# A state-space scan's convolution response: its state sum on TensorE during the attention blocks, a channel-inner layout for U, and early scan loads

### What does this kernel compute?

```python
        h = _layernorm(x, norm_gamma, norm_beta)
        uvg = h @ in_w + in_b
        u, v, g = jnp.split(uvg, 3, axis=-1)
        u = jax.nn.silu(_depthwise_conv(u, conv_w, conv_b))
        eA = jnp.exp(-jnp.exp(A_log))

        def step(s, ut):
            s = s * eA[None] + ut[..., None] * B_p[None]
            yt = jnp.sum(s * C_p[None], axis=-1) + ut * D_p[None]
            return (s, yt)
...
        y = y * jax.nn.sigmoid(g) + jax.nn.silu(v)
        y = y @ out_w + out_b
        return residual + y
```

### What was edited?

- K is formed during attention. In the last slots of each of the 8 attention blocks GpSimd writes four pieces of 128 x 512 products t * (-exp(A_log)) into `kx`, with 64 states of two channels on the 128 partitions; in the first slots of the next block ScalarE takes their exponentials. In slot 31 TensorE sums over the states by 16 small matmuls with weights `cbz` (B*C, zero elsewhere), VectorE copies the sum to `kst` and adds D, and SyncE stores it in four parts. Each block gives the response of 32 channels.
- The former response work of the gated stage is gone from GpSimd, ScalarE and VectorE.
- U is laid out as [tile, channel] and no longer as [channel, tile]: its rows are now written contiguously, and the copy `Ug` of the scan reads it with a stride.
- Memory is shared otherwise, so that both `Tt` buffers, `eab` and both `Pm` buffers exist during the gated stage. The first two Toeplitz blocks and decays are loaded, and the first two `Pm` formed, in that stage and no longer after it.
- `w_s2`, `cw_b` and some small tiles now lie in the memory of `kx`, and the two steps called "taps" move from slots 59 and 63 to 43 and 47 of the first block.

```diff
@@ -53,6 +53,9 @@
 KPAD = 2 * P
+KPW = INNER // 2 // B
+KQ = KPW // NC
+KR = 2 * KQ
 NE1, FFN = 8, 512
@@ -105,10 +108,17 @@
-        cw_b = sb("cw_b", [P, TAPS, INNER])
-        bias_rows = sb("bias_rows", [TAPS + 1, INNER])
-        inb3 = sb("inb3", [TAPS, INNER])
-        valid = sb("valid", [TAPS + 1, 3, P])
+        kx = sb("kx", [P, KPW, P])
+        kx_flat = kx[:, :, :].rearrange("p j t -> p (j t)")
+        cw_b = kx_flat[:, 0:TAPS * INNER].rearrange("p (j i) -> p j i", i=INNER)
+        bias_rows = kx_flat[0:TAPS + 1, 3 * INNER:4 * INNER]
+        inb3 = kx_flat[0:TAPS, 4 * INNER:5 * INNER]
+        valid = kx_flat[0:TAPS + 1, 5 * INNER:5 * INNER + 3 * P].rearrange("p (j i) -> p j i", i=P)
+        w_s2 = kx_flat[:, 5 * INNER + 3 * P:5 * INNER + 5 * P].rearrange("p (j i) -> p j i", i=P)
+        cbz = sb("cbz", [P, INNER // 2, KR])
+        kst = sb("kst", [P, KPAD])
+        pos0 = sb("pos0", [P, P])
+        d_k = sb("d_k", [P, B])
         zeros = sb("zeros", [P, 2 * P])
...
@@ -172,7 +181,7 @@
         space[-1] = only_b
-        U = sb("U", [P, INNER, TILES])
+        U = sb("U", [P, TILES, INNER])
         SG = sb("SG", [P, TILES, INNER])
@@ -186,7 +195,15 @@
         xk = sb("xk", [P, TILES, D + 1])
-        Tt0 = sb("Tt0", [P, CG, P])
+
+        space.append(ExitStack())
+        Tt = [sb(f"Tt{n}", [P, CG, P]) for n in range(2)]
+        eab = sb("eab", [P, CG * NST])
+        space.append(ExitStack())
+        xnb = [sb(f"xnb{n}", [P, TPB, D]) for n in range(2)]
+        xT4 = [sb(f"xT4{n}", [P, S]) for n in range(2)]
+        space.pop().close()
+        Pm = [sb(f"Pm{n}", [P, CG, NST]) for n in range(2)]
@@ -196,23 +213,9 @@
         svb = [sb(f"svb{n}", [P, INNER]) for n in range(2)]
-        hold_ab = [sb(f"hold_ab{n}", [P, 2, NST]) for n in range(3)]
-        kpart = sb("kpart", [P, 2, P])
+        space.pop().close()
         space.append(ExitStack())
-        xnb = [sb(f"xnb{n}", [P, TPB, D]) for n in range(2)]
-        xT4 = [sb(f"xT4{n}", [P, S]) for n in range(2)]
-        space.pop().close()
-        kexp = [sb(f"kexp{n}", [P, 2, KB, P]) for n in range(2)]
-        pos0 = sb("pos0", [P, P])
-        krow = sb("krow", [P, 2, KPAD])
-        dp = sb("dp", [P, 2])
-        space.pop().close()
-
-        space.append(ExitStack())
-        Tt = [Tt0, sb("Tt1", [P, CG, P])]
-        eab = sb("eab", [P, CG * NST])
-        Pm = [sb(f"Pm{n}", [P, CG, NST]) for n in range(2)]
         Om = [sb(f"Om{n}", [P, CP, P]) for n in range(2)]
...
@@ -519,25 +514,27 @@
                     load_rows(k, 3)
+                if G == 10:
+                    sp.wait_ge(ea_ready, 1)
+                    sp.dma_start(ea_dram.rearrange("(h p) n -> p h n", p=P),
+                                 kst[:, 0:P].rearrange("p (h n) -> p h n", h=2)).then_inc(ea_stored, 16)
+                if 0 <= k - 1 < B and l == 33:
+                    w = k - 1
+                    sp.wait_ge(kst_step, w + 1)
+                    for g in range(NC):
+                        i0 = 2 * KPW * w + KR * g
+                        sp.dma_start(k_dram[i0:i0 + KR, :], kst[BLK * g:BLK * g + KR, :]).then_inc(k_stored, 16)
                 if 0 <= k < B:
...
             sp.wait_ge(xs_zero, N_ZERO * 16)
-            for to, of in K_LOADS:
-                sp.dma_start(to, of).then_inc(k_loaded, 16)
-
-            sp.wait_ge(ea_ready, 1)
-            sp.dma_start(ea_dram.rearrange("(h p) n -> p h n", p=P), hold_ab[0][:, :, :]).then_inc(ea_stored, 16)
-
             sp.wait_ge(poolB, N_POOLB)
...
                          spare[:, :, None], allow_slow_non_contiguous=True).then_inc(slots_init, 16)
-            sp.wait_ge(krow_ready, 2)
-            sp.dma_start(k_dram.rearrange("(h p) k -> p h k", p=P), krow[:, :, :]).then_inc(k_stored, 16)
-
-            sp.wait_ge(k_stored, 16)
+            sp.wait_ge(k_stored, 16 * NC * B)
+            sp.wait_ge(ea_stored, 16)
@@ -557,11 +554,6 @@
             toeplitz(0, 0, True)
-            sp.wait_ge(ea_stored, 16)
-            sp.wait_ge(sv_done, TILES)
-            sp.wait_ge(u_done, TILES)
-            sp.wait_ge(sig_ready, 3 * TILES)
-            sp.wait_ge(vg_psum, TILES)
             decay_rates(0)
...
@@ -655,6 +650,17 @@
                 pool.tensor_tensor(w_cv[:, :, :], w_cv[:, :, :], cw_b[:, :, :], ALU.mult).then_inc(pool1, 1)
+
+            def response_arguments(w, j):
+                if j == 0:
+                    if w == 0:
+                        pool.wait_ge(ms_filled, filled("taps", 1))
+                    else:
+                        pool.wait_ge(ms_filled, filled("K", w - 1))
+                a = KPW * w + KQ * j
+                pool.tensor_tensor(kx[:, KQ * j:KQ * j + KQ, :], pos0[:, None, :].to_broadcast([P, KQ, P]),
+                                   nea_pair[:, a:a + KQ][:, :, None].to_broadcast([P, KQ, P]),
+                                   ALU.mult).then_inc(kx_arg, 1)
@@ -759,16 +765,18 @@
                     reorder(k + 1, 1, (47, 51, 54).index(l))
+                if now and l in (56, 58, 60, 62):
+                    response_arguments(k, (56, 58, 60, 62).index(l))
                 if G == -WIN + 50:
                     layer1_constants()
+                if G == 20:
+                    pool.wait_ge(ea_stored, 16)
+                    pool.memset(kst[:, :], 0.0).then_inc(kst_zero, 1)
...
             pool.wait_ge(xs_zero, N_ZERO * 16)
-            pool.memset(krow[:, :, :], 0.0).then_inc(poolB, 1)
-            pool.iota(pos0[:, :], [[1, P]], base=0, channel_multiplier=0,
-                      allow_small_or_imprecise_dtypes=True).then_inc(poolB, 1)
             pool.iota(eidx[:, :, :], [[0, TILES], [1, NE1]], base=0, channel_multiplier=0,
@@ -800,46 +808,11 @@
                                    ALU.mult).then_inc(z_ready, 1)
-            def distances(b, m, first):
-
-                if not first:
-                    pool.wait_ge(kred_done, b - 1)
-                    settle(pool)
-                pool.tensor_tensor(kexp[m][:, :, :, :], pos0[:, None, None, :].to_broadcast([P, 2, KB, P]),
-                                   hold_ab[0][:, :, bass.ds(KB * b, KB)][:, :, :, None].to_broadcast([P, 2, KB, P]),
-                                   ALU.mult).then_inc(karg_ready, 1)
-
-            def weigh(b, m):
-
-                pool.wait_ge(kexp_ready, b + 1)
-                settle(pool)
-                pool.tensor_tensor(kexp[m][:, :, :, :], kexp[m][:, :, :, :],
-                                   hold_ab[1][:, :, bass.ds(KB * b, KB)][:, :, :, None].to_broadcast([P, 2, KB, P]),
-                                   ALU.mult).then_inc(kweighed, 1)
-                pool.wait_ge(kweighed, b + 1)
-                settle(pool)
-                pool.tensor_tensor(kexp[m][:, :, 0:KB // 2, :], kexp[m][:, :, 0:KB // 2, :],
-                                   kexp[m][:, :, KB // 2:KB, :], ALU.add).then_inc(kmul_ready, 1)
             for m in range(2):
                 norm_rows(m, m, True)
-            pool.wait_ge(poolB, N_POOLB)
-            pool.wait_ge(ea_ready, 1)
-            pool.wait_ge(cb_ready, 1)
-            pool.wait_ge(lgt_psum, B)
-            distances(0, 0, True)
-            distances(1, 1, True)
-            weigh(0, 0)
-            for b in range(2):
-                norm_rows(b + 2, b, False)
-                weigh(b + 1, 1 - b)
-                distances(b + 2, b, False)
-            with pool.Fori(1, B // 2 - 1) as b2:
+            with pool.Fori(1, B // 2) as b2:
                 for m in range(2):
-                    b = 2 * b2 + m
-                    norm_rows(b + 2, m, False)
-                    weigh(b + 1, 1 - m)
-                    distances(b + 2, m, False)
-            weigh(B - 1, 1)
+                    norm_rows(2 * b2 + m, m, False)
@@ -994,6 +967,18 @@
                     mm.then_inc(ms_filled, 1)
+                if was and l == 31:
+                    w = k - 1
+                    pe.wait_ge(ms_emptied, filled("K", w) - 1)
+                    pe.wait_ge(kx_exp, NC * w + NC)
+                    if w == 0:
+                        pe.wait_ge(cbz_ready, 2 * KQ)
+                    for q in range(KQ):
+                        for g in range(NC):
+                            j = KQ * g + q
+                            mm = pe.matmul(MS[BLK * g:BLK * g + KR, 0:P], cbz[:, KPW * w + j, :], kx[:, j, :],
+                                           start=(q == 0), stop=(q == KQ - 1), skip_group_check=True)
+                    mm.then_inc(ms_filled, 1)
                 if was and l == 43:
...
@@ -1336,6 +1321,12 @@
                     act.activation(a128[:, :], nea_pair[:, :], ACT.Exp, scale=float(P)).then_inc(a128_ready, 1)
+                    act.activation(kst[:, 0:P], kst[:, 0:P], ACT.Exp).then_inc(ea_ready, 1)
+                if was and l in (0, 2, 4, 6):
+                    j = l // 2
+                    act.wait_ge(kx_arg, NC * (k - 1) + j + 1)
+                    x = kx[:, KQ * j:KQ * j + KQ, :]
```

(123 more changed lines are left out.)

### What did one profiled run look like?

How to read it: one execution, slowest core, us unless ns; L and a number is a source line. 1 busy time by engine, 2 the same in 40 slices (tenths; PEclk the granted TensorE clock), 3 DMA queues, 4 the chain that set the end, 5 groups by cost and what they waited for, 6 DMA issues and landing times.

```text
span 1067.9 us, 18356 instructions
## 1 busy us (share of the span) xinstructions
PE 815.6 (76%) x6570; PEld 420.1 (39%) x6570; DVE 682.8 (64%) x1263; ACT 549.5 (51%) x1067; POOL 542.0 (51%) x621
## 2 busy tenths in 40 slices
PE   0248998889898988998889974875477576889890
PEld 0113333333333332333333321853354355767680
DVE  6647656756866768677677732488899654434338
ACT  1212646646665656556566574253457444566452
POOL 1737647639558486594765300483475760212223
PEclk9998889989999999999999995586798867999995
DMA  7583954946838658487395100000000587887232
GB/s 199 111 195 129 189 127 146 200 108 147 199 118 183 171 142 197 100 190 189 124 205 130 51 1 10 1 1 0 1 0 0 156 228 182 233 240 218 82 94 79
DMA packets 125676, 135.44 MB, mean 127 GB/s; under 512 B 23177, under 2 KB 111138, under 8 KB 123938
## 3 DMA queue, kind: packets, MB, share of 16 engines
q1 hardware_dynamic: 114082, 96.45, 38.4%
q10 hardware_dynamic: 9472, 33.82, 10.0%
q0 software_dynamic: 2048, 4.21, 1.1%
HBM read 97.79 MB, written 36.27 MB: 126 GB/s over the span
## 4 chain that ended last, share of the span: by engine, by line
PE 40%; DVE 25%; issue 12%; POOL 11%; DMA 7%; ACT 3%; SPq 1%; DVEq 0%; ACTq 0%; POOLq 0%
PE AV L935 8%; PE MX L900 8%; DVE nmax L1595 7%; DMA Tt<-k_scratch 4%; PE FF L925 4%; POOL xs_scratch L847 3%; POOL xg L712 3%; DVE U L1828 2%; PE MX L1184 2%; DVE OT L1601 2%; POOL qs L669 2%; PE MX L1246 1%; DVE KT L1554 1%; PE MB L944 1%; PE MA L1176 1%
## 5 line engine op out<-in xcount | busy, mean ns | idle before, releaser
L1595 DVE TENSOR_REDUCE nmax<-MX 128x1 f32<-128x512 f32 x512 | 333.1, 682 | 171.1 <-PE MX L900 169.6
L1309 ACT ACTIVATE E<-EX 128x512 f32<-128x512 f32 x512 | 293.7, 598 | 194.4 <-PE EX L911 190.1
L900 PE MATMUL MX<-KT,QT 48*128 48x512 bf16 x512 | 195.1, 419 | 58.0 <-DVE nmax L1595 37.0
L911 PE MATMUL EX<-QT,KT 51*128 51x512 bf16 x512 | 195.1, 418 | 6.3 <-ACT E L1309 6.0
L712 POOL TENSOR_TENSOR xg<-xg,xnT 128x512 f32<-128x512 f32 x128 | 163.1, 1289 | 19.8 <-DMA xg<-gate_scratch 19.8
L900 PEld LDWEIGHTS MX<-KT,QT 48*128 48x128 bf16 x512 | 63.9, 145 | 217.8 <-DVE nmax L1595 161.6
L925 PE MATMUL FF<-xg,w_r 64*128 64x512 f32 x256 | 137.2, 616 | 11.4 <-POOL xg L712 11.4
L935 PE MATMUL AV<-E,vp 128*32 128x512 f32 x1024 | 140.7, 622 | 0.7 <-ACT E L1309 0.7
L926 PE MATMUL MA<-xg,w_r 64*128 64x512 f32 x256 | 137.9, 619 | 0.0
L863 POOL DMA_INDIRECT moe_scratch<-route_buf,row_to x32 | 31.1, 972 | 109.8 <-DVE route_buf L1898 102.5
L1083 PE MATMUL MX<-w_cv,hR 128*128 128x256 f32 x192 | 56.9, 440 | 38.6 <-DVE vgb L1824 38.6
(11 more groups left out here) (285 smaller groups left out, 1451.6 us busy)
## 6 DMA issues: line engine op xcount, KB each, us to landing
xg<-gate_scratch ACTq DMA_DIRECT2D x64, 512.0 KB, 4.3
Tt<-k_scratch SPq DMA_DIRECT2D x16, 1024.0 KB, 8.3
qk_scratch<-parts SPq DMA_DIRECT2D x32, 384.0 KB, 6.5
QT<-qk_scratch SPq DMA_DIRECT2D x16, 768.0 KB, 8.7
KT<-qk_scratch SPq DMA_DIRECT2D x16, 768.0 KB, 11.0
qk_scratch<-parts SPq DMA_DIRECT2D x32, 256.0 KB, 6.5
eab<-ea_scratch SPq DMA_DIRECT2D x16, 512.0 KB, 5.0
qk_scratch<-parts SPq DMA_DIRECT2D x32, 128.0 KB, 6.9
```

Of the source, the lines that this page charges most:

```text
L900: pe.matmul(MX[n % 2][:, :], fixed(QT, 0, NROW, t, h, c), moving(KT, 0, NROW, t, h), start=True, stop=True).then_inc(mx_psum, 1)
L911: pe.matmul(EX[n % 2][:, :], fixed(KT, HALF, AROW, t, h, c), moving(QT, HALF, AROW, t, h), start=True, stop=True).then_inc(ex_psum, 1)
L1309: act.activation(E[:, a % 2, h, :], EX[n % 2][:, :], ACT.Exp, scale=float(HD) ** -0.5).then_inc(e_ready, 1)
L1595: dve.tensor_reduce(nmax[t % 2][:, :, :].rearrange("p h c -> p (h c)")[:, u:u + 1], MX[G % 2][:, :], AX.X, ALU.max, negate=True).then_inc( ...
```

### What were the times without the change?

| | |
|---|---|
| time, median of 3 runs | 1066.55 us (1065.09 to 1074.03) |
| the profiled execution | 1070.1 us, its span 1067.9 us |
| PE / PEld busy | 815.6 us (76%) / 420.1 us (39%) |
| DVE busy | 682.8 us (64%) |
| ACT busy | 549.5 us (51%) |
| POOL busy | 542.0 us (51%) |
| granted TensorE clock, mean | 0.906 |
| chain that ended last | PE 40%, DVE 25%, issue 12%, POOL 11%, DMA 7%, ACT 3% |
| attention blocks, roughly | 25 to 640 us |
| gated stage | 697 to 845 us |
| scan with all experts woven in | from about 888 us |

### What did the forecast say?

The prediction took a chain through three engines as the bound, with VectorE pacing the gated stage and GpSimd's late scatters behind it. Full loop 59 us earlier, attention 11 us dearer: 1066.5 - 59 + 11 = 1018.5 us, range 1000 to 1042.

### What happened to the run time?

Run time went down by 5.3%.

The changed kernel takes 1010.68 us (1008.62 to 1016.82), beside 1068.12 us for the kernel before on the same chip: ratio 0.9465, 95% interval 0.9406 to 0.9525. That is 57 us less, inside the range given. The profiled execution has a span of 1009.4 us at a mean granted clock of 0.929.

A forecast was written before the change was run, and what follows sets the result against it.

The forecast's parts named there:

- The stage would go from VectorE's bound to TensorE's: Gated stage: TensorE becomes the limit, 12 us a batch instead of VectorE's 16.5; stage ends near 809 us instead of 845.
- The scatters would move inside the stage: GpSimd's scatters, free at about 765 us, take 40 + 5.5 us and land near 811 us, inside the gated stage.
- Fifteen to twenty microseconds from the stage's end to the full loop: After the gated stage: first four groups need some 15 us for two more blocks; full loop starts near 828 us.
- Attention would pay 11 us: Attention blocks: new work costs 1.3 us a block, 10 us in all, plus 1 us for spreading the weights.
- The sum: Whole kernel: full loop 59 us earlier, attention 11 us dearer, 1066.5 - 59 + 11 = 1018.5 us.
- The other way out: Attention: no new work fits gaps, 9.1 us a block, 73 us in all, kernel 1080 us; slower by over 1% 0.02.

### Why was the prediction right?

The prediction had the kernel take 1018.5 us, in a range of 1000 to 1042. It takes 1010.7 us, 5.3% less than before. The mechanism held: the gated stage went from VectorE's pace to TensorE's, the scatters moved inside it, and attention paid a small price. Three terms were mis-sized. That the total is only 8 us off is partly luck, as their errors had different signs. "Full loop" below is the scan loop with the experts' work woven in.

**The main cause.** In the gated stage of layer 1, where TensorE convolves 32 tiles and VectorE adds biases and forms U and SV, GpSimd formed the scan's convolution response with products of 128 x 2048. They held back VectorE's products of two SBUF operands, whose 0.41 us became up to 4.0 us, and steps of the routing beside them, and so made TensorE wait for free buffers and for the routing. With products of the old size put back into the changed kernel (its early loads undone as well), with no other engine given work for them, the stage went from 91 to 138 us, the first expert work came 47 us later, and the ratio to the kernel before rose from 0.954 to 0.991. VectorE's own reductions were the small part: with them put back alone the stage grew from 93 to 102 us and the ratio was 0.9505 instead of 0.9465. The stage was 149 us long before the change, 56 us more than now; 47 and 8 us make up nearly all of it. The division is not exact, as the products put back wait for no exponentials and come more densely than they did.

**The stage would go from VectorE's bound to TensorE's: right, mis-sized.** The prediction took 12 us a batch, from TensorE's 51.6 busy us for four batches. It is 9.95 us (the fourth to seventh batch start on TensorE at 756.8, 766.7, 776.7 and 786.6 us). Two things were wrong with 51.6 / 4. The stretch from 768 to 834 us held more than four batches, by its matmuls on L1083 18 tiles, which makes 11.5 us a batch:

```profile
L1083 PE MATMUL MX<-w_cv,hR 128*128 128x256 f32 x108 | 30.7, 426 | 14.4 <-DVE vgb L1824 14.4
```

And it was broken by waits and had a granted clock of 0.92; the mean of these matmuls is 426 ns there and 379 ns in the kernel after. At the full clock a tile takes 1.29 + 0.86 us. A busy time counted while the engine waits and its clock falls is not its bound once the waits are gone. The first two batches, with the routing, took 33 us up to their last SV and not the 40 us that were forecast, the other six 60 us and not 72. So the stage took 93 us instead of the 112 that were forecast.

**The scatters would move inside the stage: right.** They start at 768 us (765 forecast) and have landed before the experts' loads are issued. In the kernel before they started at 829 us and the chain that ended last ran through all of them. In a run in which they started 28.5 us later and nothing else was changed, the first expert work came 19.4 us later behind the stage's end. Their share in this change is small, though: in the run with the products put back and the loads late, the chain did not pass through the scatters, and it was 40.1 us from the stage's end to the first expert work, against 45.4 us before. So the late scatters cost the kernel before at most about 5 us there, an estimate from these two intervals; with the 11 us of the early loads that is the 17 us by which this gap became shorter. Nor were GpSimd's products alone what made them late: GpSimd waited 52.9 us in that stage for ScalarE's exponentials of the response (us in total, times, longest us):

```profile
POOL kexp L816 <- ACT kexp L1390: 52.9, 6, 17.9
```

**Fifteen to twenty microseconds from the stage's end to the full loop: too little.** The forecast was 19 us, from 809 us until the decays of group 4 have landed at 828. It took 26 us, from 805.9 to 831.6 us: 16 exponentials for Om stand before the third Pm on ScalarE, which alone releases the buffer for the fourth decay load, and the decays of group 4 then take 8.9 us behind the experts' loads. It was 42 us before. With the early loads of the change undone it is 11 us longer than with them.

**Attention would pay 11 us: right in sign, the place missed.** The stage after attention began 16.4 us later in the one pair of traces, where times from the start are uncertain by some us. In steady blocks the new work costs 0.6 us a block (up to 1.1 us in the other traces with it), less than the 1.3 us that were counted. But in the drain of the attention pipeline 10.7 us were lost, which the prediction did not have: TensorE's clock went from 2.4 to 1.2 GHz at about 631 us instead of 643 us. With only the last four of the response's exponentials and their GpSimd products left out, the drain took 41.6 us instead of 53.6. The Trainium skill says in "TensorE: Matmul & The Clock Gate", section "What's actually happening", that the throttled clock is the default and that activity lifts it. The traces here agree only in part. The clock fell in a drain where TensorE waits again and again for ScalarE's exponentials. But in the 31 us behind the fall TensorE was busy for 28.7 us by the records and the clock stayed at 1.2 GHz, while without those four exponentials it stayed at 2.4 GHz with TensorE busy for 14.8 of 18 us. What spacing makes it fall was not settled.

**The sum.** At the start of the full loop the prediction had -59 + 11 = -48 us; the traces have 831.6 - 887.3 = -56 us. The stage gave 19 us more than forecast; attention took 5 us more and the gap behind the stage 7 us more. The loop and the tail behind it gave another 2 us, where nothing was forecast.

**The other way out.** The kernel could have become slower if no new work in attention had fitted into gaps, 9.1 us a block. It cost 0.6 us in a steady block: the other engines had the gaps.

**The layout of U** played no part in the time. With the old layout alone the kernel took 1011.6 us, ratio 0.9455 as against 0.9465. The strided product is 0.19 us longer, in a stage where VectorE has 13 of 52.5 us to spare.

### What carries over to other kernels?

Before moving work to a GpSimd that looks free, see what VectorE does at the same time: a long GpSimd instruction stretched VectorE's short ones with two SBUF operands up to its own length. Of the 64 busy microseconds of VectorE in a 66 us stretch of the kernel before, some 24 were such waiting, an estimate from its 18 U and 18 SV, which took 42.5 us together and at 0.6 and 0.42 us each would take 18. Take an engine's own bound from operations measured when nothing holds them and at the full clock, not from its busy time in a stretch that another engine sets, and count the operations in that stretch. And look at the drain of a pipeline by itself: a little extra work that costs next to nothing while it is full can cost more there than in all full blocks together.

### What was not expected of the hardware?

The length of the hold: U and SV took 0.41 us or up to 3.86 us beside GpSimd products of 3.6 to 3.9 us, and additions with one operand in PSUM kept 0.42 and 0.69 us beside such a product. A step of the routing on 128 x 32 values, with one SBUF input, took 3.47 us instead of 0.18. And the clock: four exponentials of 0.6 us on ScalarE and the work that feeds them, placed where attention drains, moved the fall of TensorE's clock by over 10 us, though two of the four start only after the fall. The drain took 50.8 to 54.7 us in six profiled kernels with them and 41.6 and 42.9 us in the two without.
